# Graph layer on one core: rank matmuls over aligned runs of 16, offsets spread over 80 partitions, one-hots and masks as products of 16-bit pairs

### Which function is being tuned?

```python
# x: 6250 x 128; src, dst: 100000; edge_feat: 100000 x 10
h, z = x, concatenate([x[src], x[dst], edge_feat], axis=1)
g = sigmoid(z @ gate_w + gate_b)
c = softplus(z @ cand_w + cand_b)
agg = segment_sum(g * c, src, num_segments=6250)
agg_bn = (agg - mean(agg, 0)) * rsqrt(var(agg, 0) + 1e-5) * gamma + beta
out = layernorm(x + softplus(h + agg_bn))
```

### What does the change do?

`own` is laid out with the edge column innermost and a fiftieth, empty block; a rank matmul reads runs of 16 bf16 values (5 pieces of 16, in two halves of 25 blocks, 400 columns) where it read runs of 10 (8 pieces, 490 columns). The group offsets, which came to one partition over memory and were read with a stride, are multiplied out by GpSimd against an identity on 80 partitions and summed by a matmul over those 80. The scatter rows are found between the rank reductions, and not behind them. In the pair loop a one-hot is 128 wide and not 256, with 8 masks in place of 4; all ten one-hots are one instruction and the masked records eight, and both read their broadcast operand as pairs of 16-bit values. The permuting matmuls are 10 of 256 columns and not 20 of 128. GpSimd no longer splits the source table: TensorE computes each sum three times and subtracts the parts already taken (`minus_ident`), and ScalarE casts. The attribute split's subtractions move from GpSimd to VectorE, ahead of the counts.

```diff
-        own = own_a[:, :].bitcast(BF16).rearrange("p (b t) -> p b t", b=NB)
...
+        own = own_a[:, :].bitcast(BF16).rearrange("p (k b m) -> p k b m", b=B1, m=M)
...
-        groups_row = work[0:1, O_ROW:O_RING].bitcast(BF16).rearrange("p (m s b) -> p m s b", s=S2, b=B1)
...
+        offsets = work[0:M, O_ROW:O_RING].bitcast(BF16).rearrange("p (k s b m) -> p k s b m", s=S2, b=B1, m=PM)
+        masks = work[:, O_ROW:O_ROW + GR * EP].bitcast(BF16).rearrange("p (k t w) -> p k t w", k=GR, w=2)
...
         def rank_ps(r, s):
-            return z_ps[0:Q, r, s * 512:s * 512 + NB * PM]
+            banks = z_ps[:, s, :].rearrange("p (h w) -> p h w", h=2) if r == 0 else (sum_ps, turn_ps)[s]
+            return banks[0:Q, :, 0:BH * PM]
...
-                         groups_d.rearrange("(p m) b -> p (m b)", p=1)).then_inc(groups_loaded, 16)
...
+            pool.wait_ge(idents_ready, 3)
+            pool.wait_ge(base_step, 7)
+            for p in range(PIECES):
+                pool.tensor_tensor(offsets[:, p, :, :, :], groups_bf[:, :, :].unsqueeze(3).to_broadcast([M, S2, B1, PM]),
+                                   ident_bf[0:M, p * PM:(p + 1) * PM].unsqueeze(1).unsqueeze(1).to_broadcast([M, S2, B1, PM]),
+                                   ALU.mult).then_inc(offsets_ready, 1)
...
-                    pool.wait_ge(middle_ready, nb + 1)
-                    pool.tensor_tensor(src_part(nb, 2), src_rest[:, k % XR, :], src_part(nb, 1), ALU.subtract).then_inc(low_ready, 1)
...
-                    pool.wait_ge(high_ready, nb + 1)
-                    pool.tensor_tensor(src_rest[:, k % XR, :], src_rest[:, k % XR, :], src_part(nb, 0), ALU.subtract).then_inc(rest_ready, 1)
...
-                    act.wait_ge(rest_ready, nb + 1)
-                    nc.scalar.copy(src_part(nb, 1), src_rest[:, k % XR, :]).then_inc(middle_ready, 1)
+                    act.wait_ge(less_high, nb + 1)
+                    nc.scalar.copy(src_part(nb, 1), src_ps(k % XR)).then_inc(middle_ready, 1)
+                now = table(it, u, 3)
+                if now:
+                    nb, k, _ = now
+                    act.wait_ge(less_middle, nb + 1)
+                    nc.scalar.copy(src_part(nb, 2), src_ps(k % XR)).then_inc(low_ready, 1)
...
-                    nc.scalar.copy(src_rest[:, k % XR, :], src_ps(k % 2))
-                    nc.scalar.copy(src_part(nb, 0), src_ps(k % 2)).then_inc(high_ready, 1)
+                    nc.scalar.copy(src_part(nb, 0), src_ps(k % XR)).then_inc(high_ready, 1)
...
-            for b in range(NB):
-                v.tensor_scalar(own[0:Q, b, :], hi[0:Q, :], float(b), None, ALU.is_equal).then_inc(own_ready, 1)
+            for b in range(B1):
+                v.tensor_scalar(own[0:Q, :, b, :], hi[0:Q, :].rearrange("p (k m) -> p k m", m=M), float(b), None,
+                                ALU.is_equal).then_inc(own_ready, 1)
...
+            for k, done in enumerate((attr_high, attr_middle)):
+                for q in range(4):
+                    cols = slice(q * (EP // 4), (q + 1) * (EP // 4))
+                    dve.wait_ge(done, q + 1)
+                    v.tensor_tensor(attr[0:Q, cols, :], attr[0:Q, cols, :], parts[0:Q, cols, k * A:(k + 1) * A],
+                                    ALU.subtract).then_inc(attr_rest, 1)
...
-                    v.tensor_reduce(some[:, :, :, c], z_ps[0:Q, r, :].rearrange("q (s w) -> q s w", s=S2)[:, :, 0:NB * PM]
-                                    .rearrange("q s (b m) -> q s m b", m=PM), AX_X, ALU.max).then_inc(rank_read, 1)
...
+            def bases(p):
                 dve.wait_ge(ring_loaded[p % 2], 32 * (p // 2 + 1))
                 v.scalar_tensor_tensor(out=delta_ring[:, p % 2, :], in0=groups_ring[:, p % 2, :], scalar=row_iota[:, 0:1],
                                        in1=delta_ring[:, p % 2, :], op0=ALU.is_le, op1=ALU.mult).then_inc(picked, 1)
                 dve.wait_ge(picked, p + 1)
                 v.tensor_reduce(row_base[:, p * PC:(p + 1) * PC], delta_ring[:, p % 2, :].rearrange("p (k b) -> p k b", b=B1),
                                 AX_X, ALU.max).then_inc(bases_read, 1)
...
+            for p in range(PIECES):
+                some = place[0:Q, p * PM * PAIR:(p + 1) * PM * PAIR].rearrange("q (m s c) -> q s m c", m=PM, s=S2)
+                for c in range(CH):
+                    dve.wait_ge(ranked, p * CH + c + 1)
+                    r = (p * CH + c) % 2
+                    for s in range(S2):
+                        last = v.tensor_reduce(some[:, s, :, c], rank_ps(r, s).rearrange("q h (b m) -> q m h b", m=PM), AX_XY, ALU.max)
+                    last.then_inc(rank_read, 1)
+                if p:
+                    bases(2 * p - 2)
+                    bases(2 * p - 1)
...
+            v.tensor_scalar(slot_i[0:Q, :], place_i[0:Q, :], GR - 1, None, ALU.bitwise_and).then_inc(place_step, 1)
+            v.tensor_scalar(place_i[0:Q, :], place_i[0:Q, :], 3, None, ALU.logical_shift_right).then_inc(place_step, 1)
             v.tensor_scalar(rows[:, :], row_base[:, :], row_iota[:, 1:2], None, ALU.add).then_inc(rows_ready, 1)
-            v.tensor_scalar(begun, tile_iota, block_end[:, 0:1], None, ALU.is_ge).then_inc(base_step, 1)
+            for k in range(GR):
+                v.tensor_scalar(masks_i[0:Q, k, :], slot_i[0:Q, :], float(k), float(0x3f803f80), ALU.is_equal, ALU.mult).then_inc(place_step, 1)
+            v.tensor_scalar(column[0:Q, :, :].rearrange("p t w -> p (t w)").bitcast(I32), place_i[0:Q, :], float(0x10001), None,
+                            ALU.mult).then_inc(place_step, 1)
...
-                for c in range(PAIR):
-                    v.tensor_scalar(hots[0:Q, r, c, :], slot_iota[0:Q, :], column[0:Q, bass.ds(m * PAIR + c, 1)], None, ALU.is_equal)
-                v.tensor_tensor(masked[0:Q, r, :, :, :], parts[0:Q, bass.ds(m * PAIR, PAIR), :].unsqueeze(2).to_broadcast([Q, PAIR, MASKS, RC]),
-                                masks[0:Q, :, bass.ds(m * PAIR, PAIR)].rearrange("q k c -> q c k").unsqueeze(3)
-                                .to_broadcast([Q, PAIR, MASKS, RC]), ALU.mult).then_inc(masked_ready, 1)
+                cols = bass.ds(m * PAIR, PAIR)
+                v.tensor_tensor(hots[0:Q, r, :, :].rearrange("q c (h w) -> q c h w", w=2),
+                                slot_iota[0:Q, :].rearrange("q (h w) -> q h w", w=2).unsqueeze(1).to_broadcast([Q, PAIR, P // 2, 2]),
+                                column[0:Q, cols, :].unsqueeze(2).to_broadcast([Q, PAIR, P // 2, 2]), ALU.is_equal)
+                for k in range(GR):
+                    last = v.tensor_tensor(masked[0:Q, r, k, :, :].rearrange("q c (h w) -> q c h w", w=2),
+                                           parts[0:Q, cols, :].rearrange("q c (h w) -> q c h w", w=2),
+                                           masks[0:Q, k, cols, :].unsqueeze(2).to_broadcast([Q, PAIR, RC // 2, 2]), ALU.mult)
+                last.then_inc(masked_ready, 1)
...
                     after(pe, rank_read, k - 1)
                     for s in range(S2):
-                        to = rank_ps(k % 2, s).rearrange("q (b m) -> q b m", m=PM)
-                        def ones_of(i):
-                            t = (i * S2 + s) * M + p * PM
-                            return own[0:Q, :, t:t + PM]
-                        pe.matmul(to, rank_m[0:Q, 0:Q], ones_of(c), start=True, stop=False)
-                        for i in range(c):
-                            pe.matmul(to, ones_bf[0:Q, 0:Q], ones_of(i), start=False, stop=False)
-                        mm = pe.matmul(to, eights[0:1, 0:Q], groups_row[:, p * PM:(p + 1) * PM, s, 0:NB].rearrange("q m b -> q b m"),
-                                       start=False, stop=True)
+                        for h in range(2):
+                            to = rank_ps(k % 2, s)[:, h, :].rearrange("q (b m) -> q b m", m=PM)
+                            half = slice(h * BH, (h + 1) * BH)
+                            def ones_of(i):
+                                return own[0:Q, i * S2 + s, half, p * PM:(p + 1) * PM]
+                            pe.matmul(to, rank_m[0:Q, 0:Q], ones_of(c), start=True, stop=False)
+                            for i in range(c):
+                                pe.matmul(to, ones_bf[0:Q, 0:Q], ones_of(i), start=False, stop=False)
+                            mm = pe.matmul(to, eights[:, 0:Q], offsets[:, p, s, half, :], start=False, stop=True)
                     mm.then_inc(ranked, 1)
...
+            def src_sum(k, stop=False):
+                pe.matmul(src_ps(k % XR), x_t[:, k % XR, :], w_src[:, :], start=True, stop=False)
+                pe.matmul(src_ps(k % XR), ones_bf[0:3, :], bias_parts[:, :], start=False, stop=stop)
...
+                now = table(it, u, 2)
+                if now:
+                    nb, k, _ = now
+                    pe.wait_ge(high_ready, nb + 1)
+                    src_sum(k)
```

(105 more changed lines are left out.)

80 lines of the change are left out of this document (35 added, 45 removed).

### What did one profiled run look like?

One profiled execution on the slowest core, in us unless ns is written; L12 is line 12 of the kernel. 1 busy time (PEld: TensorE's weight loads), 2 busy tenths in 40 slices (PEclk: granted clock), 3 DMA queues, 4 the chain that ended last, 5 costly groups with the idle time before them and its releaser, 6 DMA issues.

```text
span 1879.3 us, 38986 instructions
## 1 busy us (share of the span) xinstructions
PE 1321.7 (70%) x9440; PEld 1006.7 (54%) x9441; DVE 1370.6 (73%) x2866; ACT 1168.0 (62%) x2124; POOL 1234.0 (66%) x1179
## 2 busy tenths in 40 slices
PE   7599954677666577777777777777777777777530
PEld 7123213455454456666666666666666666666410
DVE  5122249999999857777777777777777777777587
ACT  0500003444444268888888888888888888888635
POOL 0700004888888677777777777777777777777446
PEclk9999999776776589999999999999999999999865
DMA  9400013222222244444444444444444444444802
GB/s 310 172 0 0 0 47 107 85 91 91 87 92 83 73 108 110 110 109 113 113 113 107 113 113 114 113 112 112 108 112 110 112 113 112 113 114 109 121 10 68
DMA packets 190954, 187.94 MB, mean 100 GB/s; under 512 B 128895, under 2 KB 149453, under 8 KB 190791
## 3 DMA queue, kind: packets, MB, share of 16 engines
q0 software_dynamic: 47808, 130.61, 25.1%
q1 hardware_dynamic: 135748, 40.81, 9.6%
q10 hardware_dynamic: 7360, 16.07, 2.3%
HBM read 140.91 MB, written 46.44 MB: 100 GB/s over the span
## 4 chain that ended last, share of the span: by engine, by line
POOL 47%; issue 24%; DVE 7%; DMA 4%; PE 1%; ACT 1%; POOLq 0%; DVEq 0%; SPq 0%; ACTq 0%
POOL work L516 37%; POOL records L507 6%; DVE work L820 2%; POOL edges L502 2%; POOL own_a L497 1%; DMA work<-dst_table,late 1%; DMA records<-work,rows 1%; DVE work L821 1%; DMA late<-records 1%; DMA work<-groups_d 1%; DVE work L953 1%; POOL own_a L551 1%; DVE work L949 0%; DVE edges L913 0%; DVE work L920 0%
## 5 line engine op out<-in xcount | busy, mean ns | idle before, releaser
L516 POOL DMA_INDIRECT work<-dst_table,late x836 | 850.9, 1018 | 259.8 <-issue 252.3
L643 ACT ACTIVATE work<-work 128x1024 f32<-128x1024 f32 x627 | 671.7, 1071 | 0.2
L870 DVE TENSOR_TENSOR work<-z_ps,work 128x768 f32<-128x768 f32 x209 | 200.1, 957 | 273.7 <-PE z_ps L1077 273.6
L1096 PE MATMUL z_ps<-own_a,work 128*128 x2508 | 391.1, 279 | 0.0
L1077 PE MATMUL z_ps<-work,ident 128*128 128x256 f32 x418 | 148.6, 438 | 282.0 <-DMA work<-dst_table,late 282.0
L507 POOL DMA_INDIRECT records<-work,rows x160 | 229.4, 1434 | 89.3 <-ACT work L628 39.0
L1096 PEld LDWEIGHTS z_ps<-own_a,work 128*128 128x128 bf16 x2508 | 252.1, 101 | 32.3 <-issue 0.2
L888 DVE SCALAR_TENSOR_TENSOR work<-work 128x1024 f32<-128x1024 f32 x209 | 254.3, 1217 | 0.2
L820 DVE TENSOR_SCALAR work<-slot_iota,work 125x256 bf16<-125x256 int16 x800 | 234.5, 368 | 6.9 <-PE attr_ps L1049 6.9
L863 DVE TENSOR_TENSOR work<-work,sum_ps 128x128 f32 x836 | 232.3, 278 | 4.9 <-DVE work L863 4.9
L1077 PEld LDWEIGHTS z_ps<-work,ident 128*128 128x128 f32 x418 | 63.1, 190 | 320.1 <-DMA work<-dst_table,late 320.0
(11 more groups left out here) (177 smaller groups left out, 1880.2 us busy)
## 6 DMA issues: line engine op xcount, KB each, us to landing
records<-late ACTq DMA_DIRECT2D x4, 3344.0 KB, 28.6
late<-records SPq DMA_DIRECT2D x209, 64.0 KB
work<-dst_table,late POOLq DMA_INDIRECT x836
dst_table<-edges SPq DMA_DIRECT2D x49, 128.0 KB, 1.7
work<-delta_d SPq DMA_DIRECT2D x8, 500.0 KB, 3.9
work<-in_edge_attr_dram SPq DMA_DIRECT2D x1, 3500.0 KB
x_in<-in_x_dram SPq DMA_DIRECT2D x48, 64.0 KB, 2.0
out_dram<-work SPq DMA_DIRECT2D x6, 448.0 KB
```

What stands on the lines that cost most here:

```text
L516: pool.indirect_dma_start(out=dst_rows[:, r, j, :], out_offset=None, in_=dst_table, in_offset=bass.IndirectOffsetOnAxis(ap=rec[:, r, j, DS ...
L643: nc.scalar.activation(to[:, b, :], source[:, b, :], function, **scaling).then_inc(logs_ready, 1)
L870: v.tensor_tensor(z[:, b, 0:(G - 1) * D2], z_ps[:, b, 0:(G - 1) * D2], dst_rows[:, r, 0:G - 1, :].rearrange("p j d -> p (j d)"), ALU.add). ...
L1096: mm = pe.matmul(to, hot_t[:, b, j * P:(j + 1) * P], src_parts[:, bass.ds(at[j] * (3 * D2) + k * D2, D2)], start=False, stop=k == 2 and j ...
```

### What were the times without the change?

| quantity | value |
| --- | --- |
| median of three runs | 1878.98 us |
| profiled execution, its own time and its span | 1881.1 us, 1879.3 us |
| busy share: TensorE, VectorE, ScalarE, GpSimd | 70%, 73%, 62%, 66% |
| first rank matmul begins | 68.5 us |
| stretch 66 to 258 us (rank stage), busy of 192: TensorE, VectorE | 189.50, 46.01; clock 1.00 |
| stretch 258 to 297 us (places and rows), busy of 39: TensorE, VectorE | 4.49, 27.19 |
| stretch 297 to 420 us (pair loop), busy of 123: TensorE, VectorE, ScalarE, GpSimd | 85.22, 121.11, 55.61, 100.72; clock 0.76 |
| stretch 420 to 540 us (pair loop), busy of 120, the same | 79.31, 116.78, 58.59, 106.76; clock 0.73 |
| stretch 540 to 648 us (pair loop), busy of 108, the same | 71.99, 102.49, 44.62, 84.61; clock 0.64 |
| stretch 648 to 1760 us (main stage), busy of 1112, the same | 823.18, 840.88, 925.70, 850.96; clock 0.97 |

### What was predicted before the run?

The prediction took TensorE to bound the rank stage and VectorE the pair loop, with GpSimd binding the loop after the change. Its terms summed as 1879 - 110 - 22 + 6 - 30 = 1723 us, range 1685 to 1785.

### Faster or slower?

Change in run time: -8.3%.

The changed kernel takes 1723.36 us, the median of four runs (1720.22 to 1724.33), beside 1879.48 us for the kernel before (1875.82 to 1880.34): ratio 0.917, 95% interval 0.916 to 0.919, 156 us less.

| stage | before | after | saved | forecast |
| --- | --- | --- | --- | --- |
| until the first rank matmul | 68.5 | 73.5 | -5.0 | -6 |
| rank stage | 194.4 | 110.6 | 83.8 | 110 |
| places and rows | 34.1 | 6.6 | 27.5 | 22 |
| pair loop, until the first gather | 361.4 | 307.9 | 53.5 | 30 |
| gathers, messages, tail | 1220.9 | 1223.9 | -3.0 | 0 |

The account below looks back on a forecast made before the run.

Parts of the forecast that it names:

- The step on aligned runs: Rank stage: aligned runs reach the contiguous rate, so 400 matmuls of 400 columns at 0.18 us take 72 us.
- The size of the rank stage: Rank stage: TensorE and VectorE close in work, the stage comes to about 82 us, 110 us saved.
- the step that lets the two overlap almost fully: Rank stage: TensorE's 72 us beside VectorE's 50 reductions and some 20 us of row bases give about 82 us.
- places stage: Stage after the ranks: loses the row bases and a wait, about 22 of 39 us saved.
- The late start: Before the ranks: VectorE splits the attributes ahead of the counts, so ranks begin some 6 us later.
- The pair loop: Pair loop: VectorE falls from 4.4 to 3-3.5 us a turn, then GpSimd's scatters bind at 4.0 us; 30 us saved.
- a slower end: Rival: no pair gain, TensorE near 7 us a turn, aligned runs at half rate; about 1950 us, chance 0.03.

### Why was the prediction right in its sum and wrong in its reasons?

**The main cause.** The strided read of the group offsets is what the kernel paid for. The kernel before with nothing changed but the offsets (made by GpSimd over 80 partitions, read in one contiguous row) took 1740.47 us, 136 us less than its 1876.77; the whole change gives 156. Of the 136 us, 119.5 are the rank stage (194.4 to 74.9 us) and 14.3 its earlier start, without the trip of the offsets over memory. With the stride alone put back, the changed kernel took 1818.7 us, 95 us more: some 24 of them before TensorE is past its wait for VectorE's short chain, as GpSimd's fill is strided too, and 70 behind it, to the end of the stage. Whether the single partition, on which the offsets lay before, helped to hold the clock down was not tried by itself.

**The step on aligned runs was wrong.** The prediction read 0.41 us for a matmul of 490 columns as the price of runs of 10 values, against twenty contiguous ones at twice the rate, and expected the rate to double with runs of 16. With runs of 10 kept and only the offsets contiguous, such a matmul follows after 0.21 us; with runs of 16 moved off their boundary by 4 bytes, one of 400 columns after 0.19 us in place of 0.17, 5 us in the whole kernel. The slow matmuls ran at 1.2 columns per ns, TensorE's lower clock, and the contiguous ones, in another stage, at the upper. The profile before hides this: it gives the rank stage a clock of 1.00, but the trace has no clock record ahead of 304.4 us, and there twenty equal matmuls go from 2.31 to 1.28 us. With the offsets alone put back to a stride, in the changed kernel, the granted clock of the rank stage fell from 0.91 to 0.72, and matmuls on `own` followed after 0.33 us while it was at the lower level and after 0.17 us while it was at the upper, their operands unchanged. The expected rate was reached, but for another reason.

**The size of the rank stage was wrong.** Forecast were 82 us, measured 110.6. The work of both engines was sized well: TensorE 72 us forecast and 77 measured from 84.9 us on, VectorE 70 and 67. What failed is the step that lets the two overlap almost fully. About 10 of the missing 29 us are a block between two engines: while GpSimd multiplied out the offsets, VectorE instructions of 0.2 us took 2.1 to 2.9 us. A wait that lets VectorE's chain pass first took the kernel to 1710.81 us, the stage ending 10.3 us earlier. The rest was not taken apart by a run. The row bases (about 20 us of VectorE) now stand between the reductions, TensorE runs out of buffers there and pauses up to 4.3 us, and its clock is granted at 0.91 over the stage. The kernel before with contiguous offsets alone, without the bases between, was at the upper clock from 57.7 us to the end of the stage and needed 74.9 us. That speaks for the 27.5 us won in the places stage, forecast as 22, being largely paid back in the rank stage, but to move the bases back alone was not tried.

**The late start came out right, as the difference of two larger terms.** 6 us were forecast for the attribute split ahead of the counts, and 5.0 measured. The kernel before with the new offsets alone, its split still on GpSimd, begins its ranks at 54.2 us and the changed kernel at 73.5. So the split on VectorE (eight subtractions, 18.0 us) and what else differs there costs 19.3 us, and the offsets without their trip over memory give 14.3 back.

**The pair loop was wrong in its limit and in its size.** The prediction let GpSimd's two scatters bind at 4.0 us a turn, 30 us saved; the loop saved 53.5. While tables are made a turn took 3.4 us on average (68 in 233.3 us), with GpSimd busy for 150.6 of the 233.3 us: its scatters did not bind, TensorE did, 230.5 us busy, its clock at 0.99. VectorE's part fell to 2.8 us a turn, below the forecast 3 to 3.5, because both forms of product go at 1.7 to 1.8 times the rate of single values (0.82 us against 1.48 for 1280 elements, 0.25 against 0.41 for 320). The prediction had given TensorE near 7 us in turns that make tables as the way to a slower end, at the lower clock; a full TensorE was granted the upper, and the longest of these turns took 4.2 us. Behind the tables the shortest turns took 2.6 us, and two took 10.0; with each of these goes one scatter's instruction on GpSimd of 12.5 or 8.0 us, which ends 0.8 us after VectorE's unbroken row of products.

**A slower end is near, by a way that the prediction did not have.** It wanted three things for it: no gain from pairs, a TensorE at the lower clock in the loop, and aligned runs at half rate. The first alone was enough. With the products read without pairs the kernel took 1919.0 us, 43 more than the kernel before on the same chip (1875.81). Of its loop of 504 us, 128 us are more than VectorE's own work. Ten scatters' instructions of 16 to 29 us stand in it, where one alone takes 0.96, and each lasts until 0.8 to 1.1 us after VectorE's unbroken row of products has ended. The granted clock was lower too (0.84 and 0.80 for 0.99), and its share was not separated.

**The sum.** Saved 83.8 + 27.5 + 53.5, lost 5.0 + 3.0, makes 156.8 us; forecast were 110 + 22 + 30 - 6 = 156. The errors of the rank stage and of the loop cancel, and that they do is luck. The 3 us in the main stage, whose instructions are the same, were not followed up.

### What carries over to other kernels?

Before a slow matmul is put down to its operand, divide its columns by the time to the next one: 1.2 columns per ns is TensorE's lower clock, whatever the clock column says ahead of its first record, and what goes with it may be a neighbour, here one strided matmul in each short group. Try the smallest part of a large change alone: 136 of 156 us came from the layout of one operand and the way it was brought in.
Where VectorE's products have both inputs in SBUF and GpSimd issues the transfers, it may pay to leave VectorE pauses, or to move the transfers to another queue (neither was tried here); an engine made faster in such a loop can make it slower: with two of the three source sums taken from TensorE the kernel took 1762.12 us, 39 us more (its granted clock was lower too).

### What did the runs show of the hardware that was not expected?

- A matmul reading bf16 with a stride of 200 bytes on one partition and one with a stride of 100 bytes on 80 partitions both passed 0.49 columns per ns, and the second hardly changed between the two levels of the clock (0.82 and 0.80 us for 400 columns); runs of 10 and of 16 values passed 2.3 to 2.4 at the upper level. The Trainium skill, SBUF — State Buffer, section "Door 1: The DMA port swizzle", gives lines of 16 bytes and a penalty for each access that crosses to a new one; the stride agrees, and in its direction so does the small price of 16-value runs off a boundary (0.19 us for 0.17).
- The clock column read 1.00 through the whole rank stage of the kernel before, while its matmuls passed 1.2 columns per ns; so it did in the changed kernel until 90.6 us. The first clock records, at 304.4 and 90.9 us, agree with the change of pace. The Trainium skill, TensorE: Matmul & The Clock Gate, section "Seeing it yourself", warns that clock events in a trace can be unreliable; here the events that were recorded fit the pace of the matmuls. What misleads is the 1.00 shown ahead of the first.
- GpSimd and VectorE held each other up: 49-element VectorE instructions took up to 2.87 us beside GpSimd pieces of 2.85 us, and 0.18 to 0.26 us once GpSimd waited for them; one scatter's instruction took 29.18 us beside VectorE's products. All ten scatters of 16 to 29 us with the products unpaired, and both long ones of the changed kernel (12.53 and 7.95 us), end 0.8 to 1.1 us after VectorE's unbroken row, so the products hold them up; the order of the two engines was not changed by itself here. In the kernel before, VectorE is as full in the loop (121.11 of 123 us), but two thirds of that are one-hots with a single tensor input, and its longest scatter took 2.63 us. The Trainium skill, SBUF — State Buffer, section "Who interferes with whom", has the exclusive lock and agrees on the first; it infers that products of two tensors leave the issue of transfers alone, and there the runs differ and decide.
- Two 16-bit values per step where the broadcast operand repeats pairs: 0.82 us against 1.48 us for 1280 elements. The Trainium skill, VectorE: DVE Perf Modes, section "Mode 2×_1P — pack two bf16 into one 32-bit read", asks for 16-bit values that lie next to each other in memory; the trace agrees.
